# Projecting the queries once per quarter of the heads instead of once, and writing them in place

## The edit

The weight columns and the bias are laid out on the host so that one projection yields one quarter of the heads three times (32 rows each) and 32 rows of zeros. Each "query" step becomes four, one for each quarter. ScalarE writes 96 rows of high halves straight into q_st; VectorE then overwrites the middle 32 rows with the low halves. The twelve DMAs and their semaphores go. wq grows from 128 x 2 x 128 to 128 x 2 x 4 x 128. A scan waits for the quarter that it uses. comb_t moves into the memory of f_w, with a wait for the last use of those weights.

```diff
@@ -132,10 +132,10 @@
             out.append((at + n * every, step))
 
 
-    put(-50, ("norm", 0, 0), ("keys", 0), ("normed", 0, 0), ("turn", 0, 0), ("query", 0, 0))
+    put(-50, ("norm", 0, 0), ("keys", 0), ("normed", 0, 0), ("turn", 0, 0), *[("query", 0, 0, j) for j in range(J)])
     for name, *steps in (("scale_q", ("scale_q",)), ("norm1", ("norm", 0, 1)), ("stack0", ("stack", 0, 0)),
                          ("ctx_r", ("ctx_r",)), ("normed1", ("normed", 0, 1)), ("turn1", ("turn", 0, 1)),
-                         ("query1", ("query", 0, 1)),
+                         ("query1", *[("query", 0, 1, j) for j in range(J)]),
                          ("keys1", ("keys", 1)), ("v_ones", ("v_ones",)), ("values0", ("values_in", 0)),
                          ("values1", ("values_in", 1)), ("gates", ("gates",), ("bias", 0, 0), ("bias", 0, 1)),
                          ("ffn_w", ("ffn_w",))):
@@ -162,7 +162,10 @@
             at = 8 * (FIRST[l, b] + J)
             for step, gap in zip(steps[l], CHAINS[l, b]):
                 at += gap
-                put(at, step)
+                if step[0] == "query":
+                    put(at, *[(*step, j) for j in range(J)])
+                else:
+                    put(at, step)
     put(8 * SPLIT_SLOT, *[("split", n) for n in range(3 * CHUNKS)], every=SPLITS)
     for n in range(B * ET):
         at = 8 * EXPERTS + n * TILE
@@ -259,8 +262,8 @@
         ctx_r = sb("ctx_r", [C + 1, B, G, 32])
         wk = sb("wk", [C + 1, 2, D])
         wv = sb("wv", [C + 1, 2, D])
-        wq = sb("wq", [128, 2, D])
-        bq = sb("bq", [128, 2])
+        wq = sb("wq", [128, 2, J, 128])
+        bq = sb("bq", [128, 2, J])
         w1 = sb("w1", [128, HID])
         b1 = sb("b1", [128, 2])
         w2 = sb("w2", [128, 2, D])
@@ -277,7 +280,7 @@
         w_hi = [sb(name, [128, ET * 128], F32R) for name in ("eg_hi", "eu_hi", "ed_hi")]
 
         room = [st[:].rearrange("p a b c -> p (a b c)") for st in (k_st[0], q_st[0])]
-        comb_t = sb("comb_t", [E, B, T])
+        comb_t = f_w[0:E, :, :].rearrange("e n f -> e (n f)")[:, 0:B * T].rearrange("e (b t) -> e b t", b=B)
         comb_row = q_st[1][:, 0, :, :].bitcast(F32)
 
         h_silu = [t[:, 0, :, :].rearrange("p q d -> p (q d)") for t in (xn, o_tok)]
@@ -338,7 +341,6 @@
         g_read = [sem("g_read0"), sem("g_read1")]
 
         q_hi_done = sem("q_hi_done")
-        q_in = [sem(f"q_in{n}") for n in range(2 * B)]
         max_split = sem("max_split")
         clamped = sem("clamped")
 
@@ -443,14 +445,8 @@
                     for r, src in enumerate((k_hi[l], k_hi[l], k_lo[l])):
                         sp.dma_start(k_rows[l][32 * r:32 * r + 32, :, :], src).then_inc(k_in[l], 16)
                 if step[0] == "query":
-                    _, l, b = step
-
-                    wait_g_read(sp, g_turn[step])
-                    for r, src in enumerate((qk_hi, qk_lo, qk_hi)):
-                        sp.dma_start(q_st[l][32 * r:32 * r + 32, b, :, :].bitcast(F32), src[:, b, :])\
-                            .then_inc(q_in[l * B + b], 16)
-                    if (l, b) == (0, 1):
-
+                    if step[1:] == (0, 1, 0):
+                        wait_g_read(sp, g_turn[step])
                         sp.dma_start(gate_in[:], a["gates"]).then_inc(ld_gate, 16)
                         sp.dma_start(bias_out[:], a["bias_out"]).then_inc(ld_gate, 16)
                         sp.dma_start(f_int, a["f_int"]).then_inc(ld_ffn, 16)
@@ -569,14 +565,12 @@
                     act.wait_ge(ld_gate, 32)
                     nc.scalar.activation(gate[:], gate_in[:], ACT.Tanh).then_inc(tanh_done, 1)
                 elif kind == "query":
-                    _, l, b = step
-                    turn = g_turn[step]
+                    _, l, b, j = step
+                    turn = g_turn[step]
+                    act.wait_ge(q_scaled, 1)
                     wait_g_full(act, turn)
-                    if l:
-                        act.wait_ge(q_in[b], 16 * 3)
-                    act.wait_ge(q_scaled, 1)
-                    nc.scalar.activation(qk_hi[:, b, :].bitcast(F32R), g_bank(turn), ACT.Identity,
-                                         bias=bq[:, l:l + 1]).then_inc(q_hi_done, 1)
+                    nc.scalar.activation(q_st[l][0:96, b, j, :], g_bank(turn)[0:96, :], ACT.Identity,
+                                         bias=bq[0:96, l, j:j + 1]).then_inc(q_hi_done, 1)
                 elif kind == "shift":
                     u = step[1]
                     act.wait_ge(tr_full, tr_turn[step] + 1)
@@ -640,6 +634,7 @@
                     nc.scalar.copy(hi, raw[:, n % 4, 0:hi.shape[1]]).then_inc(split_hi, 1)
                 elif kind == "comb":
                     act.wait_ge(tr_full, tr_turn[step] + 1)
+                    wait_g_full(act, g_turn[("ffn_down", B - 1)])
                     nc.scalar.copy(comb_t[:, step[1], :], tr[0:E, :]).then_inc(tr_read, 1)
                 elif kind == "up":
                     n = step[1]
@@ -657,7 +652,7 @@
                     else:
                         act.wait_ge(last_weighed, 1)
                     if n == 0:
-                        act.wait_ge(q_in[2 * B - 1], 16 * 3)
+                        act.wait_ge(q_hi_done, J * 2 * B)
                     nc.scalar.copy(h_hi[n % RING], h_all[n % RING]).then_inc(h_hi_done, 1)
                 elif kind == "finish":
                     b = step[1]
@@ -773,11 +768,12 @@
                         nc.vector.tensor_tensor(x_lo[:, b, :], xt[:, b, :], x_hi[:, b, :].bitcast(F32),
                                                 ALU.subtract).then_inc(halves_done, 1)
                 elif kind == "query":
-                    _, l, b = step
-                    turn = g_turn[step]
-                    dve.wait_ge(q_hi_done, l * B + b + 1)
-                    nc.vector.scalar_tensor_tensor(qk_lo[:, b, :].bitcast(F32R), g_bank(turn), bq[:, l:l + 1],
-                                                   qk_hi[:, b, :], ALU.add, ALU.subtract)\
+                    _, l, b, j = step
+                    turn = g_turn[step]
+                    dve.wait_ge(q_hi_done, J * (l * B + b) + j + 1)
+                    lo = q_st[l][32:64, b, j, :]
+                    nc.vector.scalar_tensor_tensor(lo, g_bank(turn)[32:64, :], bq[32:64, l, j:j + 1],
+                                                   lo.bitcast(F32), ALU.add, ALU.subtract)\
                         .then_inc(g_read[turn % 2], 1)
                 elif kind == "scan":
                     _, u, k = step
@@ -934,18 +930,19 @@
                         last = nc.tensor.transpose(tr[:, q * 128:(q + 1) * 128], xn[:, b, q, :], ident[:])
                     last.then_inc(tr_full, 1)
                 elif kind == "query":
-                    _, l, b = step
+                    _, l, b, j = step
                     turn = g_turn[step]
                     wait_g_free(pe, turn)
                     pe.wait_ge(q_scaled, 1)
                     pe.wait_ge(tr_read, tr_turn[("turn", 2 * l, b)] + 1)
-                    mm(g_bank(turn), wq[:, l, :], xt[:, b, :]).then_inc(g_full[turn % 2], 1)
+                    mm(g_bank(turn), wq[:, l, j, :], xt[:, b, :]).then_inc(g_full[turn % 2], 1)
                 elif kind == "scan":
                     _, u, k = step
                     l, b, j = UNITS[u]
                     n = 2 * QT * u + k
+                    if k == 0:
+                        wait_g_read(pe, g_turn[("query", l, b, j)])
                     if k == 0 and j == 0:
-                        pe.wait_ge(q_in[l * B + b], 16 * 3)
                         pe.wait_ge(zeroed, 1 + 2 * l)
                     if k == 0 and b == 0:
                         pe.wait_ge(k_ready[l], j + 1)
@@ -1140,6 +1137,11 @@
     tok = lambda v: v.reshape(B, QT, 128, D).transpose(0, 2, 1, 3)
 
     heads = lambda v: v.reshape(-1, G, J, DH).transpose(0, 1, 3, 2).reshape(-1, D)
+
+    def thrice(w):
+        parts = w.reshape(-1, 32, J).transpose(0, 2, 1)
+        return _np.concatenate([parts, parts, parts, _np.zeros_like(parts)], 2)
+
     row = lambda v, n=128: _np.broadcast_to(v.reshape(1, -1), (n, v.size))
     ctx_rows = lambda w, b: _np.concatenate([w, b.reshape(1, -1)], 0)
     head_mask = _np.zeros((128, G), _np.float32)
@@ -1160,8 +1162,8 @@
         "ctx_t": i["ctx_768"].transpose(2, 0, 1),
         "wk": _np.stack([ctx_rows(heads(i[f"L{l}_xattn_Wk"]), heads(i[f"L{l}_xattn_bk"])) for l in range(2)], 1),
         "wv": _np.stack([ctx_rows(i[f"L{l}_xattn_Wv"], i[f"L{l}_xattn_bv"]) for l in range(2)], 1),
-        "wq": _np.stack([heads(i[f"L{l}_xattn_Wq"]) for l in range(2)], 1),
-        "bq": _np.stack([heads(i[f"L{l}_xattn_bq"])[0] for l in range(2)], 1),
+        "wq": _np.stack([thrice(heads(i[f"L{l}_xattn_Wq"])) for l in range(2)], 1),
+        "bq": _np.stack([thrice(heads(i[f"L{l}_xattn_bq"]))[0].T for l in range(2)], 1),
         "is_rest": is_rest,
         "head_mask": head_mask,
```

## What the kernel has to compute

```python
x = x + tanh(g_xattn[0]) * L0_xattn(layernorm(x), ctx)   # q, k, v; softmax; MLP 128-256-128 on top
x = x + tanh(g_ffn[0])   * L0_ffn(layernorm(x))          # silu(x Wg) * (x Wu), Wd, int8-like weights
x = x + tanh(g_xattn[1]) * L1_xattn(layernorm(x), ctx)   # scores clipped, softmax, Wo
x = x + tanh(g_ffn[1])   * L1_moe(layernorm(x))          # 8 experts, top 2, all computed densely
# in each attention:
q = (x @ Wq + bq).reshape(B, N, 16, 8)
k = (y @ Wk + bk).reshape(B, M, 16, 8)
scores = einsum('bnhd,bmhd->bhnm', q, k) / sqrt(8)
out = einsum('bhnm,bmhd->bnhd', softmax(scores), v)
```

## Baseline

| | before |
|---|---|
| median of 3 runs | 342.87 us (340.96 to 343.66) |
| span of the profiled execution | 343.4 us |
| TensorE matmul busy | 269.2 us (78%) |
| TensorE weight load busy | 179.4 us (52%) |
| VectorE busy | 221.4 us (64%) |
| ScalarE busy | 149.2 us (43%) |
| GpSimd busy | 138.6 us (40%) |
| queries to q_st by DMA: high halves x8, low halves x4 | 5.4 and 5.6 us from issue to landing |

### Its profile

The page is one execution under the profiler, slowest core; times in us unless marked ns, Lnnn a source line. Parts: engine busy times, 40 slices in busy tenths (PEclk is TensorE's granted clock), DMA queues, the critical chain, the costliest instruction groups (busy, mean ns, idle before and its releaser), DMA issues. The chain is left out here.

```text
span 343.4 us, 3866 instructions
## 1 busy us (share of the span) xinstructions
PE 269.2 (78%) x1248; PEld 179.4 (52%) x1248; DVE 221.4 (64%) x528; ACT 149.2 (43%) x266; POOL 138.6 (40%) x115
## 2 busy tenths in 40 slices
PE   0234998998998739978678887978799999899993
PEld 0113765665644326645355653656666666667661
DVE  4155767774744226687588994468676767777664
ACT  1100334565453302446556555625544445444452
POOL 9020008900100213234354210365367777677770
PEclk9999999999999876989999996998899999999999
DMA  3172690000000091102931002101010111111000
GB/s 104 40 103 24 85 187 2 0 2 1 0 3 0 0 178 52 55 25 66 150 115 53 3 0 84 42 31 31 2 63 31 31 32 46 43 35 62 2 0 31
DMA packets 11544, 15.56 MB, mean 45 GB/s; under 512 B 2290, under 2 KB 7284, under 8 KB 11524
## 3 DMA queue, kind: packets, MB, share of 16 engines
q1 hardware_dynamic: 10706, 15.02, 19.2%
q10 hardware_dynamic: 818, 0.30, 0.3%
HBM read 10.63 MB, written 0.56 MB: 33 GB/s over the span
## 5 line engine op out<-in xcount | busy, mean ns | idle before, releaser
L786 DVE TENSOR_REDUCE mx<-ps 128x2 f32<-128x308 f32 x128 | 57.6, 473 | 36.6 <-PE ps L903 35.7
L546 POOL TENSOR_TENSOR hid<-hid,q_st 128x512 f32<-128x512 f32 (+3 forms) x42 | 61.2, 1456 | 44.2 <-DVE hid L881 42.2
L903 PEld LDWEIGHTS ps<-k_st,q_st 128*128 128x128 f32 x256 | 47.2, 217 | 34.5 <-DVE mx L786 15.4
L903 PE MATMUL ps<-k_st,q_st 128*128 128x256 f32 (+1 forms) x256 | 52.9, 308 | 12.6 <-DMA q_st<-qk_hi 8.9
L591 ACT ACTIVATE ex<-ps 128x512 f32<-128x512 f32 x80 | 45.1, 600 | 13.5 <-PE ps L903 12.3
L903 PE MATMUL ps<-q_st,k_st 128*128 128x512 f32 x80 | 41.5, 534 | 6.2 <-ACT ex L591 3.7
L500 POOL TENSOR_SCALAR rstd<-mv 128x4 f32<-128x4 f32 x8 | 2.7, 344 | 72.8 <-DVE mv L758 72.6
L892 DVE TENSOR_TENSOR q_st<-hid,qk_lo 128x512 fp32r<-128x512 f32 x22 | 25.2, 1145 | 7.8 <-ACT qk_lo L661 7.8
L903 PE MATMUL ps<-q_st,ed_hi 128*128 128x512 f32 x44 | 20.2, 459 | 9.1 <-DVE q_st L892 8.9
L903 PEld LDWEIGHTS ps<-q_st,k_st 128*128 128x128 f32 x80 | 15.9, 200 | 18.2 <-ACT ex L591 7.9
L546 POOL TENSOR_TENSOR sg<-sg,q_st 128x512 f32<-128x512 f32 (+3 forms) x13 | 18.5, 1423 | 8.4 <-DVE sg L881 7.9
(11 more groups left out here) (140 smaller groups left out, 548.5 us busy)
## 6 DMA issues: line engine op xcount, KB each, us to landing
q_st<-comb_rows SPq DMA_DIRECT2D x16, 256.0 KB, 3.2
raw<-in_experts SPq DMA_DIRECT2D x21, 192.0 KB, 2.4
q_st<-qk_hi SPq DMA_DIRECT2D x8, 256.0 KB, 5.4
q_st<-qk_lo SPq DMA_DIRECT2D x4, 256.0 KB, 5.6
q_st<-q_st SPq DMA_DIRECT2D x6, 160.0 KB, 5.1
raw<-in_f_int SPq DMA_DIRECT2D x1, 576.0 KB, 6.7
x<-in_x SPq DMA_DIRECT2D x2, 256.0 KB, 7.0
out<-x SPq DMA_DIRECT2D x2, 256.0 KB, 2.7
```

Of the source, the lines that this page charges most:

```text
L546: ins = nc.gpsimd.tensor_tensor(h, h, comb_row[first:last, m % RING, :], ALU.mult)
L786: nc.vector.tensor_reduce(mx[:, u % 2, k // 2, 2 * (k % 2):2 * (k % 2) + 2], ps[:, A_BANK[n % 2], 0:2 * S].rearrange("p (h s) -> p h s", h=2),
L903: return nc.tensor.matmul(o, lhsT, rhs, start=start, stop=stop, skip_group_check=True)
```

## On the chip

Change in run time: +1.5%.

The changed kernel took 347.68 us (median of 4 runs, 346.96 to 348.50) beside 342.96 us (median of 4, 340.96 to 343.66) for the kernel before. The ratio is 1.0147, with a 95% interval of 1.0106 to 1.0189: 1.5% slower. Medians are over all runs of a kernel, ratios over its fast runs alone (within 1.5% of its fastest), and where the two differ the ratio counts. Run again later, on a chip where the kernel before took 341.86 us, it took 347.15 us, ratio 1.0112 (1.0030 to 1.0194).

What follows compares the result with a forecast made beforehand. TensorE was taken to bound the attention stages (busy 19.15 of 21 us between 29 and 50 us). Group terms +1, +4, -0.5 and +0.5 us gave +5 us, less 2 us for slack: 346 us, with 340 to 351 us 8 times in 10.

Steps and rivals of the forecast that it cites:

- only two of the four groups of copies had been waited for: Copies into q_st: waits of 3.25 us ahead of the first scan and 6.09 us in layer 1.
- First and second group: First: keys stacked after four quarters, 3.25 us wait not won, +1 us; second: three more projections on nearly full TensorE, +4 us.
- The order named for the first: At the start, two PSUM banks serialize the four quarters and VectorE stacks the keys only after the last, 5 us later.
- Third group: Layer 1: of the 6.09 us wait 2 us given back, two late projections cost 1.5 us; -0.5 us.
- The reason given for the loss: Third group: second and third quarters stand ahead of the scans, behind the MLP's addition on VectorE; two late projections, 1.5 us.
- Fourth group: Layer 1: 3 x 1.10 us more, less 2 to 3 us for TensorE as expert weights stop queuing behind copies; +0.5 us.
- Evictions: Each of twelve added projections brings one on ScalarE and one on VectorE (0.75 us); the first group's two are counted per quarter.
- The sum: All four groups' terms together: +5 us, before 2 us is taken off for slack elsewhere.
- 2 us for slack: Taken off the sum for slack elsewhere, since VectorE and TensorE wait for each other in turns.

## Looking back

### Why the prediction was right in direction and size, and where its steps missed

The prediction was 346 us (340 to 351), slower; measured were 347.68 us beside 342.96 us. The main cause: twelve more projections, each with an eviction on ScalarE and one on VectorE, cost 12 to 13 us, and the twelve DMA copies that they replaced had been worth only 7 to 8 us. With the added work left out and the copies gone the kernel took 333.85 us where the kernel before took 340.86 us. That the added work outweighs a real gain is what the forecast said; several of its terms had the wrong size.

The steps are compared by the start of a unit's shift eviction on ScalarE, counted from the first projection, since the traces do not start level (17.39 us before, 16.65 us after). There are 16 attention units; 0 to 3, 4 to 7, 8 to 11 and 12 to 15 use the first to fourth group of queries. What was gained is read from the kernel with the added work left out against before, what was added from the change against that kernel.

- **That only two of the four groups of copies had been waited for** held: gains came up to unit 1 (3.2 us) and from unit 7 to 8 (3.9 us), where the copies of the first and third groups had been waited for.
- **First and second group, forecast +1 and +4 us.** Together they came to +2.1 us by unit 1 and +2.4 us by the end of layer 0. The order named for the first, that the keys are stacked after the last quarter, was right: they came 3.8 us later, where 5 us had been forecast, mostly since the last of the four projections took 1.13 us and not 2.05 us. With only the first and third groups changed, unit 0 was 0.3 us late. The second group was the term most overrated. It was put at 3 x 2.05 us on a full TensorE; two of the three added projections took 1.10 and 1.12 us, as TensorE ran at its faster pace for a part of this stretch, and the last took 2.07 us after TensorE had stood 2.33 us for a PSUM bank.
- **Third group, forecast -0.5 us.** It came to -0.6 us from unit 7 to 8, out of two larger terms than forecast: 3.9 us gained, where 2 us were given, and 3.3 us lost to the added work, where 1.5 us were. That is luck, and the change run again had -1.9 us here. The reason given for the loss shows in the timeline (the third projection waits 1.62 us for VectorE, and the scan follows it).
- **Fourth group, forecast +0.5 us.** This step failed most: +3.9 us from unit 10 to 12 (+4.5 us in the change run again). The added work, evictions included, was sized right, 3 x 1.10 us forecast and 3.35 us measured from unit 10 to 11. Wrong was what the end of ScalarE's 3.79 us wait for expert weights is worth to TensorE: 0.8 us and not 2 to 3 us (that stretch took 9.35 us before, 9.43 us with the copies and the wait put back, 8.58 us without the wait and without added work). And the forecast had no term for the clock: from unit 11 to 12 the change took 1.3 us more than before, with a granted clock of 0.67 where before had 1.00. It had just stood 3.09 us for VectorE (1.68 us before), but that the standing brought the clock down is not shown: with the fourth group copied by DMA TensorE stood 1.69 us at that place and was granted 0.69 some five microseconds after it.
- **Evictions** were named in the forecast and entered the sum only through the first group's banks. By the runs they are likely the larger part: with those of the added quarters cut to 32 columns the kernel took 340.33 us, level with before, while projecting the added quarters in one pass gave 344.11 us; the intervals of the two ratios to the kernel before overlap (0.9954 to 1.0044 and 1.0000 to 1.0115).
- **The sum**, +5 us less 2 us for slack, is +3 us; +4.7 us were measured. Near it came by errors of both signs: the first two groups were put 3 us too high and the fourth 3 us too low. No run shows the 2 us of slack as such.

In the trace of before units 8 to 10 took 2.6 us longer than in the change, of which 1.6 us are a stretch with a granted clock of 0.66. It is not a gain of the change, and it is as much as the profiled execution of before lies above its median (an estimated 345.5 us for 342.96 us).

What stays open: shortening the evictions saves 4 to 5 us and shortening the matmuls 2 to 3 us, and both with their bank turns and waits 12 to 13 us (by the interval of that run's ratio, good to about 3 us). That the remainder is the part that each hides behind the other is argued from a wait of TensorE that grew from 3.09 to 3.89 us with the short matmuls, and not measured by a run of its own. Spreading the second and fourth groups' quarters over the units gave 349.39 us beside 347.15 us for the change, so the placement tried did not help; whether a newly tuned order would is open.

### What to carry to other kernels

Copies that rearrange data cost this kernel time only where somebody waited for them, or for what stood behind them in their queue. Before replacing such a copy by computing the data in place, count for each copy the wait that it really ends (here 2 of 4 groups, and a queue behind it), and price the replacement on every engine that it touches. An eviction of 32 rows took as long as one of 128 rows with the same columns, so four quarters cost four evictions. A wait seen after a change is not all due to it: look at the same place in the kernel before (1.68 us of the 3.09 us stood there already). And a wait on an engine with slack is worth little: 3.79 us less waiting on ScalarE gave 0.8 us. Before two traces are subtracted, compare their starts and their granted clock stretch by stretch; here these came to 0.7 us and 1.6 us beside an effect of 4.7 us.

### What the runs showed of the hardware

The eviction's time went with the columns and not the partitions: 743 ns for 32 x 512 and 746 ns for 128 x 512 on VectorE, 683 ns for 96 x 512 and 688 ns for 128 x 512 on ScalarE. The Trainium skill, page "VectorE: DVE Perf Modes", section "Why `tensor_reduce` can't reduce along partition axis", describes each of the 128 partition lanes as an independent pipeline through which the free dimension streams; by that, fewer partitions save no time, and the traces agree. Columns are not the whole price: cut to 32 columns, an eviction took 243 ns on VectorE and 283 ns on ScalarE, a third and two fifths of the full one for a sixteenth of the columns.

The same projection took 2.05 us at the start of both kernels and 1.10 us later, a factor of 1.9. Where the granted clock of before reads 0.66 (150 to 155 us, so in part the level of 1.2 GHz), the eight matmuls of v_main took 1.75 us, and 1.05 us ten microseconds later at 1.00. But the granted clock of before reads 1.00 (the full level, 2.4 GHz) from 29 to 50 us, although its projection at 33.05 us took 2.05 us; in the change it reads 0.77 in that stretch, and there two of four projections took 1.10 and 1.12 us. So the slow operations at the start can't be read from the clock column there, only from the durations of a repeated instruction.
